# Queries and keys for the scores: a second product by channel, or the token-wise product transposed

## The diff under test

The product by channel goes, and with it its weights (768 columns, both halves). `pairs` stays, and now serves the scores too: ScalarE copies the queries and the keys of each tile of 128 tokens from PSUM into `qkt`, the queries with 16 columns of zeros between the heads (`keep_pairs`); TensorE transposes 128 columns at a time out of `qkt` into the PSUM banks where the product by channel went (`group`). The squares for the norms are taken by GpSimd from `qkt` (`square_pairs`), for batch 0 by ScalarE from PSUM (`first_square_pairs`). VectorE's sums of the squares (`pair_norms`) move behind the next tokens' normalisation. GpSimd clears `qkt` once at the start. The keys' heads stand in another order in the weights, and three multiplications of scales read them by that order.

```diff
@@ -38,12 +38,11 @@
 QK = H * DK
 
 NQ = NG // 2 + 1
-WQ_G, WK_G = (0, 1, 4, 5), (2, 3)
-W_QK = 2 * NQ * P
-W_V = W_QK + 2 * QK
+W_QK, W_V = 0, 2 * QK
+QG = P + DK
+QT = NG * QG + 2 * P
 WA = W_V + H * DV
-FIRST_WEIGHTS = (("in_wv0", slice(W_V, W_V + 512)), ("in_wv1", slice(W_V + 512, WA)), ("in_wp", slice(W_QK, W_V)),
-                 ("in_wq", slice(0, W_QK)))
+FIRST_WEIGHTS = (("in_wv0", slice(W_V, W_V + 512)), ("in_wv1", slice(W_V + 512, WA)), ("in_wp", slice(W_QK, W_V)))
 
 WG0, WU0, WD0, WS0 = 0, NE * P, 2 * NE * P, 3 * NE * P
 WF = WS0 + P
@@ -232,6 +231,7 @@
 
             wah = ab("wah", [P, WA], F32R)
             wal = ab("wal", [P, WA], F32R)
+            qkt = ab("qkt", [P, 2, QT])
             xTh = ab("xTh", [P, L], F32R)
             xTl = ab("xTl", [P, L], F32R)
             sqqk = ab("sqqk", [P, 2, 2 * QK])
@@ -300,6 +300,28 @@
             bs2 = rb("bs2", [K, CT // 2, P])
 
         fxh, fxl, wbc = (fxh0, fxh1), (fxl0, fxl1), (wbc0, wbc1)
+        def q_cols(g):
+            return slice(QG * g - DK * (g % 2), QG * g - DK * (g % 2) + P)
+
+        def k_cols(f):
+            return slice(NG * QG + f * P, NG * QG + (f + 1) * P)
+
+        def q_heads(t):
+            slots = qkt[:, t, 0:NG * QG].rearrange("p (g x) -> p g x", x=QG)[:, :, 0:P]
+            return slots.rearrange("p g (r y) -> p g r y", y=SLOT)[:, :, :, 0:DK]
+
+        def k_heads(t):
+            return qkt[:, t, NG * QG:QT]
+
+        def by_head(x):
+            return x.rearrange("p (g r d) -> p g r d", g=NG, r=HG)
+
+        def k_by_group(x):
+            return x.rearrange("p (f r a) -> p f a r", f=2, r=HG)
+
+        def heads_by_group(x):
+            return x.rearrange("p (f a r) -> p f a r", f=2, a=2)
+
         block = ctx.enter_context(nc.Block())
         x_tiles = x_in.rearrange("(t p) d -> p t d", p=P)
         out_tiles = out.rearrange("(t p) d -> p t d", p=P)
@@ -402,9 +424,17 @@
             g.memset(zero[:, :], 0.0).then_inc(cs("zero"), 1)
             g.memset(gs[:, :, NGRP:], -9.0).then_inc(cs("sel1"), 1)
             g.memset(gr[:, :, TOPG:], -9.0).then_inc(cs("sel1"), 1)
+            g.memset(qkt[:, :, 0:NG * QG], 0.0).then_inc(cs("qkz"), 1)
             g.memset(Fpad[:, :, :], 0.0).then_inc(cs("fpad"), 1)
             g.memset(ind[:, :, :], 0.0).then_inc(cs("ind0"), 1)
             inverse_deviation(0)
+
+            def square_pairs(n, t):
+                pool.wait_ge(A("qkc"), 2 * n + t + 1)
+                pool.wait_ge(A("n2q"), 2 * (n - 1) + t + 1)
+                g.tensor_tensor(by_head(sqqk[:, t, 0:QK]), q_heads(t), q_heads(t), ALU.mult).then_inc(A("sqq"), 1)
+                pool.wait_ge(*freed("qk", n, t))
+                g.tensor_tensor(sqqk[:, t, QK:2 * QK], k_heads(t), k_heads(t), ALU.mult).then_inc(A("sqq"), 1)
 
             def value_scales(n, t):
                 pool.wait_ge(A("rr"), 2 * n + t + 1)
@@ -471,11 +501,14 @@
             first_powers(1)
             pool.wait_ge(A("rr"), 2)
             pool.wait_ge(A("vi"), 2)
-            g.tensor_tensor(vc[:, 1, :], vi[:, 1, :], rr[:, 0, 1, H:2 * H], ALU.mult).then_inc(A("vc"), 2)
+            g.tensor_tensor(heads_by_group(vc[:, 1, :]), heads_by_group(vi[:, 1, :]), k_by_group(rr[:, 0, 1, H:2 * H]), ALU.mult).then_inc(A("vc"), 2)
             scale_values(0, 1)
             for b in range(B):
                 if b + 2 < B:
                     inverse_deviation(b + 2)
+                if b + 1 < B:
+                    square_pairs(b + 1, 0)
+                    square_pairs(b + 1, 1)
                 if b:
                     output_norms(b - 1)
                 if b + 1 < B:
@@ -552,10 +585,18 @@
                 after(act, A("n2v"), 2 * n + t)
                 s.activation(sqv[:, :], v[:, n % 2, t, :], ACT.Square).then_inc(A("sqv"), 1)
 
-            def square_pairs(n, t):
+            def keep_pairs(n, t):
                 act.wait_ge(*full("qk", n, t))
-                after(act, A("n2q"), 2 * (n - 1) + t + 1)
-                s.activation(sqqk[:, t, :], PS[:, bank_of("qk", n, t), :], ACT.Square).then_inc(free_of("qk", n, t), 1)
+                if n:
+                    act.wait_ge(*full("g", n - 1, NQ - 1))
+                    after(act, A("sqq"), 4 * (n - 2) + 2 * t + 2)
+                bank = bank_of("qk", n, t)
+                s.activation(q_heads(t), by_head(PS[:, bank, 0:QK]), ACT.Copy).then_inc(A("qkc"), 1)
+                signal = free_of("qk", n, t) if n else A("qkk0")
+                s.activation(k_heads(t), PS[:, bank, QK:2 * QK], ACT.Copy).then_inc(signal, 1)
+
+            def first_square_pairs(t):
+                s.activation(sqqk[:, t, :], PS[:, bank_of("qk", 0, t), :], ACT.Square).then_inc(free_of("qk", 0, t), 1)
 
             def keep_group(n, j):
                 act.wait_ge(*full("g", n, j))
@@ -634,8 +675,11 @@
             square_values(0, 0)
             keep_values(0, 1, 0)
             keep_values(0, 1, 1)
-            square_pairs(0, 0)
-            square_pairs(0, 1)
+            act.wait_ge(cs("qkz"), 1)
+            for t in range(2):
+                keep_pairs(0, t)
+            for t in range(2):
+                first_square_pairs(t)
             square_values(0, 1)
             keep_group(0, 0)
             keep_group(0, 1)
@@ -648,8 +692,8 @@
                 more, last = n < B, b == B - 1
                 relu(NG * b + 1)
                 if more:
-                    square_pairs(n, 0)
-                    square_pairs(n, 1)
+                    keep_pairs(n, 0)
+                    keep_pairs(n, 1)
                 keep_output(NG * b)
                 if more:
                     keep_values(n, 0, 0)
@@ -849,7 +893,10 @@
                                  AX.X, ALU.add).then_inc(A("n2v"), 1)
 
             def pair_norms(n, t):
-                dve.wait_ge(*freed("qk", n, t))
+                if n:
+                    dve.wait_ge(A("sqq"), 4 * (n - 1) + 2 * t + 2)
+                else:
+                    dve.wait_ge(*freed("qk", 0, t))
                 v_.tensor_reduce(n2[:, n % 3, t, 0:2 * H], sqqk[:, t, :].rearrange("p (h d) -> p h d", d=DK),
                                  AX.X, ALU.add).then_inc(A("n2q"), 1)
 
@@ -1031,9 +1078,6 @@
                 if n + 1 < B:
                     token_stats(n + 1)
                 squares(NG * b + 1)
-                if more:
-                    pair_norms(n, 0)
-                    pair_norms(n, 1)
                 if n + 1 < B:
                     normalise(n + 1)
                 if last:
@@ -1043,6 +1087,9 @@
                     choose_experts(0)
                     combine(0)
 
+                if more:
+                    pair_norms(n, 0)
+                    pair_norms(n, 1)
                 if b:
                     for k in range(NG * q, NG * b):
                         weight_low(k)
@@ -1257,18 +1304,26 @@
                 by_token(n, t, W_QK, bank).then_inc(done, 1)
 
             def group(n, j):
+                for t in range(2):
+                    if j != 1:
+                        pe.wait_ge(A("qkc"), 2 * n + t + 1)
+                    elif n:
+                        pe.wait_ge(*freed("qk", n, t))
+                    else:
+                        pe.wait_ge(A("qkk0"), t + 1)
                 bank, done = turn("g", n, j)
                 for part in range(2):
-                    cols = slice((2 * j + part) * P, (2 * j + part + 1) * P)
-                    last = split3(PS[:, bank, part * L:(part + 1) * L], wah[:, cols], wal[:, cols],
-                                  xTh[:, :], xTl[:, :])
+                    cols = k_cols(part) if j == 1 else q_cols(j + part)
+                    for t in range(2):
+                        last = nc.tensor.transpose(PS[:, bank, part * L + t * P:part * L + (t + 1) * P], qkt[:, t, cols],
+                                                   ident[:, :])
                 last.then_inc(done, 1)
 
             def score(i):
                 if i >= NS:
                     return
                 b, g = divmod(i, NG)
-                jq, q0, k0 = WQ_G[g] // 2, WQ_G[g] % 2 * L, g // 2 * L
+                jq, q0, k0 = g // 2 * 2, g % 2 * L, g // 2 * L
                 pe.wait_ge(*freed("g", b, jq))
                 pe.wait_ge(*freed("g", b, 1))
                 after(pe, A("a"), 2 * i)
@@ -1375,7 +1430,6 @@
             pe.wait_ge(cs("wpl"), 1)
             pairs(0, 0)
             pairs(0, 1)
-            pe.wait_ge(cs("wpl"), 2)
             group(0, 0)
             group(0, 1)
             score(0)
@@ -1602,12 +1656,7 @@
     wq = np.asarray(L0_attn_a_Wq)
     wkv = np.asarray(L0_attn_a_Wkv).reshape(D, H, DK + DV)
     wk, wv = wkv[:, :, :DK], wkv[:, :, DK:]
-    slots = np.zeros((2 * NQ, D, HG, 2, DK), np.float32)
-    for g in range(NG):
-        heads = slice(HG * g, HG * (g + 1))
-        slots[WQ_G[g], :, :, g % 2] = wq.reshape(D, H, DK)[:, heads]
-        slots[WK_G[g // 2], :, :, g % 2] = wk[:, heads]
```

(12 more changed lines are left out.)

## The computation

```
q, k, v = split_heads(layernorm(x) @ Wq), ... @ Wkv
q, k, v = l2norm(q), l2norm(k), l2norm(v)
sim  = einsum('bhid,bhjd->bhij', q, k)
attn = square(relu(sim))
out  = einsum('bhij,bhjd->bhid', attn, v)
out  = tanh_norm(out)                       # tanh(n) * out / n, per head
x = x + out @ Wout
x = x + moe(layernorm(x)); x = x + mix(layernorm(x)); x = x + moe(layernorm(x))
```

## The kernel as it stood

| | |
|---|---|
| time, median of 3 runs | 558.39 us |
| the profiled execution: its time, its span | 556.18 us, 554.2 us |
| TensorE matmul busy | 528.0 us (95%) |
| TensorE weight load busy | 400.8 us (72%) |
| VectorE busy | 425.1 us (77%) |
| ScalarE busy | 372.2 us (67%) |
| GpSimd busy | 331.7 us (60%) |

### Profiler output for the unedited kernel

One profiled execution on the slowest core, in us unless ns is written; L12 is line 12 of the kernel. 1 busy time (PEld: TensorE's weight loads), 2 busy tenths in 40 slices (PEclk: granted clock), 3 DMA queues, 4 the chain that ended last, 5 costly groups with the idle time before them and its releaser, 6 DMA issues.

```text
span 554.2 us, 10167 instructions
## 1 busy us (share of the span) xinstructions
PE 528.0 (95%) x3304; PEld 400.8 (72%) x3304; DVE 425.1 (77%) x1004; ACT 372.2 (67%) x674; POOL 331.7 (60%) x280
## 2 busy tenths in 40 slices
PE   7789799999999997899999999999999999999997
PEld 6455557676666665686878878888888888888874
DVE  5886878888979687669779779779778778777675
ACT  5697758777878875454475865865865865755644
POOL 6655829384855654386466756556556555665563
PEclk9999989999999999999999999999999999999999
DMA  7401010101010104900191760940870951851920
GB/s 217 130 2 29 2 30 1 31 1 30 2 31 1 30 2 130 194 0 2 56 218 37 178 148 18 220 104 15 184 145 11 220 110 30 204 116 47 215 66 19
DMA packets 36099, 44.73 MB, mean 81 GB/s; under 512 B 5456, under 2 KB 18896, under 8 KB 36048
## 3 DMA queue, kind: packets, MB, share of 16 engines
q1 hardware_dynamic: 31360, 42.40, 33.0%
q10 hardware_dynamic: 4688, 1.71, 1.3%
HBM read 40.94 MB, written 3.15 MB: 80 GB/s over the span
## 4 chain that ended last, share of the span: by engine, by line
PE 78%; issue 6%; DVE 6%; POOL 4%; ACT 4%; DMA 1%; SPq 0%; ACTq 0%; DVEq 0%; POOLq 0%
PE PS L1224 75%; POOL hl L505 3%; DVE aT L869 1%; ACT v L546 1%; ACT rl L571 1%; DMA Osb<-wa_dram 1%; DVE n L848 1%; PE PS L1345 1%; PE PS L1359 1%; POOL v L421 1%; POOL vi L461 1%; DVE nmx L881 0%; ACT sqv L553 0%; PE PS L1487 0%; PE PS L1317 0%
## 5 line engine op out<-in xcount | busy, mean ns | idle before, releaser
L505 POOL TENSOR_TENSOR hl<-hb,hh 128x512 fp32r<-128x512 f32 x127 | 164.3, 1295 | 129.1 <-ACT hh L712 127.8
L705 ACT ACTIVATE sil<-PS 128x512 f32<-128x512 f32 (+1 forms) x136 | 80.8, 594 | 82.3 <-PE PS L1224 81.6
L1091 DVE TENSOR_TENSOR PS<-sil,PS 128x512 f32<-128x512 f32 x128 | 88.3, 690 | 58.2 <-PE PS L1224 36.6
L1224 PE MATMUL PS<-fxh,wfh 128*128 128x512 f32 x264 | 104.4, 395 | 2.9 <-issue 1.7
L1224 PE MATMUL PS<-fxl,wfh 128*128 128x512 f32 x264 | 104.0, 394 | 0.0
L1224 PE MATMUL PS<-fxh,wfl 128*128 128x512 f32 x264 | 103.8, 393 | 0.0
L712 ACT ACTIVATE hh<-hb 128x512 fp32r<-128x512 f32 x128 | 80.3, 627 | 30.7 <-DVE hb L1096 26.3
L1096 DVE TENSOR_TENSOR hb<-PS,wbc 128x512 f32<-128x512 f32 x128 | 88.5, 691 | 9.6 <-DMA wbc<-w_dram 2.8
L869 DVE SCALAR_TENSOR_TENSOR aT<-PS,rl 128x1024 f32<-128x1024 f32 x64 | 75.2, 1216 | 14.8 <-ACT rl L571 14.5
L571 ACT ACTIVATE rl<-PS 128x1024 f32<-128x1024 f32 x64 | 62.8, 1049 | 23.5 <-PE PS L1224 23.5
L425 POOL TENSOR_TENSOR sr<-n2o,half 128x32 f32<-128x32 f32 x7 | 37.9, 5421 | 49.2 <-DVE n2o L876 49.2
(11 more groups left out here) (179 smaller groups left out, 911.7 us busy)
## 6 DMA issues: line engine op xcount, KB each, us to landing
wbc<-w_dram SPq DMA_DIRECT2D x48, 512.0 KB, 11.1
wbc<-w_dram SPq DMA_DIRECT2D x32, 128.0 KB, 2.9
wbc<-w_dram SPq DMA_DIRECT2D x16, 256.0 KB, 4.2
wfs<-wf_dram SPq DMA_DIRECT2D x32, 98.0 KB, 2.1
band_dram<-zero SPq DMA_DIRECT2D x16, 80.0 KB, 1.7
band<-band_dram ACTq DMA_DIRECT2D x4, 320.0 KB, 3.0
X<-x_dram SPq DMA_DIRECT2D x1, 896.0 KB, 8.3
Osb<-wa_dram SPq DMA_DIRECT2D x3, 256.0 KB, 4.0
```

The lines of the kernel that those rows point to most:

```text
L505: g.tensor_tensor(hl[:, n % RING, :], hb[:, n % RING, :], hh[:, n % RING, :].bitcast(F32), ALU.subtract).then_inc(F("hl"), 1)
L705: s.activation(sil[0:rows, n % 2, :], PS[0:rows, G0 + n % 2, :], ACT.Silu).then_inc(F("silu"), 1)
L1091: v_.tensor_tensor(PS[:, bank, :], sil[:, n % 2, :], PS[:, bank, :], ALU.mult).then_inc(F("t"), 1)
L1224: return nc.tensor.matmul(o, w, m, start=start, stop=stop)
```

## Timing with the edit

Run time went up by 0.58%.

| | before | after |
|---|---|---|
| time, median of 22 runs each | 558.55 us (555.47 to 562.66) | 561.68 us (558.17 to 565.81) |
| ratio | | 1.0058 (95%: 1.0036 to 1.0079) |
| profiled execution: its time, its span | 556.18 us, 554.2 us | 559.62 us, 557.8 us |
| TensorE matmul busy | 528.0 us | 525.4 us |
| GpSimd busy | 331.7 us | 346.4 us |

What follows compares the result with a forecast made beforehand. The prediction saw TensorE nearly always busy, three engines close behind, and VectorE's chain limiting what steady batches keep. It summed 558.4 - 1.5 (steady batches) + 1.8 (start) to about 558.8 us, 8 in 10 between 553 and 566.

Steps and rivals of the forecast that it cites:

- the sum: Whole kernel: 558.4 us, less 1.5 kept in steady batches, plus 1.8 at the start, given as about 558.8 us.
- the start: Ahead of the first attend: clearing and copies make it longer, counted as 1.8 us in all.
- the 1.5 us that the steady batches were to keep: Five steady batches: about 0.3 us kept in each, 1.5 us in all; the rest of TensorE's saving becomes a wait.
- the low clock: TensorE: longer idle may bring one more stretch of low clock, for 3 to 4 us; not in the 558.8 us.
- 0.8 for the clearing: Start: GpSimd's clearing of 1152 columns precedes what VectorE's first instruction waits for; about 1.2 us, of which 0.8 counted.
- 1 for the copies: Start: four ScalarE copies make the first scores some 1.5 us later, of which the first attend sees about 1.
- The saving on TensorE: Each of 8 batches: 12 transposes replace 18 matmuls, sparing TensorE 0.84 us a batch, 6.7 us in all.
- the end of VectorE's chain: Steady batch: operand of the output factors' transpose, ready at 119.26 us, taken at 119.62; about 0.3 us can be kept.
- The two batches at the start that wait for VectorE's squares: Batches 0 and 1: they already wait for VectorE's squares of the scores, and give nothing.
- ScalarE's longer copies and GpSimd's four squares: Each batch: four copies replace two squares, some 0.5 us more on ScalarE; GpSimd's squares, some 3 us, should just fit.

## Afterwards

### Why the prediction was right or wrong

The prediction was 558.8 us, within 1% of before (553 to 566); the kernel took 561.68 us, 0.6% slower with an interval of 0.4 to 0.8%. The time lies in the range and within 1% of before; the sum was 2.9 us short (its terms, as written, add up to 558.7). Two of its terms missed: the start cost 3.45 us in the profiled executions where 1.8 were summed, and the 1.5 us that the steady batches were to keep did not come.

**Main cause: the start.** The first product with the values came at 26.66 us instead of 23.21, 3.45 us later, and 3.07 us of that were still there at the last such product. The change puts ScalarE's four copies ahead of the squares and of the first kept group (the scores' operands, taken out of PSUM), so TensorE sat idle for 1.78 us ahead of the first scores (1.07 before); its granted clock fell to 0.50 (1.2 GHz) and stayed there from 16 to 26 us. With 30 idle transposes filling TensorE's waits, and nothing else changed, the clock stayed at 1.00 and that product came at 24.54 us: 2.12 of the 3.45 us were the low clock. The whole took 560.46 us with them. The other 1.33 us are the longer start itself. The first product for the values was already 0.47 us late, ahead of any copy (7.92 us against 7.45), and the four copies then took 1.22 us ahead of the first squares. How much of the 1.33 us is GpSimd's clearing of the zero columns is open, since a run with the clearing moved held up VectorE in another place (24.56 us).

How often the low clock strikes is not shown. It is no property of the new start alone: in two other profiled executions, both without the change, the clock fell as well, later and for a shorter time. With a third of the replaced matmuls left out it was 0.50 from 20 to 26 us and the first product with the values came at 25.11 us; with a new order of GpSimd's later work it was 0.50 from 22 to 24 us, and the product came at 23.57 us. So the profiled execution of the kernel before, without such a fall, flatters it. The start also moves by itself: with only GpSimd's later order changed, the new kernel had that product at 27.77 us; its first product for the values had come at 9.43 us. The run times fit the split in size. At each of the six mean granted clocks that runs of both kernels share, the new one took longer, by 0.3 to 1.4 us: at 0.988, for one, 560.23 us (mean of 4) against 558.96 (mean of 6, from a later session). The rest of the 3.1 us goes with the lower clock of the new kernel's runs, 0.984 against 0.988 in the median.

The prediction summed 1.8 us for the start, 0.8 for the clearing and 1 for the copies. The delay without the low clock was 1.33 us, less than that. The clearing took 1.06 us, where about 1.2 was estimated from a row that in proportion gives 1.4. Nor did VectorE's first instruction wait for it: VectorE's four small comparisons into `sel` ran beside it and took 1.67 us instead of 0.67, and the statistics behind them began 0.94 us later. The low clock it named only as a risk beside the sum ("longer idle of TensorE may bring one more stretch of low clock", 3 to 4 us); it came, at 2.12 us in the profiled execution, and belonged in the sum with a share. The Trainium skill, "TensorE: Matmul & The Clock Gate", Part 1, "What's actually happening", says that "the default state is throttled, and activity releases the throttle"; the trace agrees on the activity, as the idle transposes alone turned 0.50 into 1.00 from 16 to 26 us.

**The saving on TensorE: the size was right, its worth was not.** Twelve transposes in place of 18 matmuls were forecast to spare 0.84 us a batch; the stretch with eight of the twelve got shorter by 0.59 us. The prediction had most of it turn into a wait in the steady batches, and 0.3 us a batch kept (1.5 us in all). Nothing was kept: the period was 26.08 us before and 26.09 after. With a third of the replaced matmuls left out of the kernel before, and no other change, it was 26.07 us, and the whole 559.27 us, 0.9998 of before: TensorE's time there was free already.

The step that failed is the end of VectorE's chain. The prediction took it to be the operand of the output factors' transpose, ready 0.36 us before TensorE took it, and so counted about 0.3 us a batch as kept. TensorE did come to that transpose sooner, 0.06 us behind its operand (122.69 and 122.75 us), but VectorE's chain goes on through the next squares to the low half of the next batch's tokens: this frees the PSUM bank that the spreading of the factors needs, 0.10 us ahead of it before the change and after. VectorE's run up to there was 8.81 us before and 8.80 us after, without a gap.

**What VectorE's run holds.** In it the floor of the norms (VectorE raises them to a least value) takes 0.99 us for 0.19, as it ends with GpSimd's scaling of the values. With the scaling put later, the floor took 0.19 us, and the period fell to 25.59 us in the changed kernel (557.44 us in all) and to 25.92 us in the old one (554.66 us). The change is then worth 0.33 us a batch, which still does not pay for its start: the changed kernel stays 2.8 us behind the old one, again with the lower clock of the two (0.9845 against 0.994). The Trainium skill, "SBUF — State Buffer", "Who interferes with whom", says of two engines, VectorE in some forms and GpSimd, that whoever comes first holds the shared ports for the whole instruction and the other blocks; the trace agrees, 0.99 against 0.19 us.

**What held.** The two batches at the start that wait for VectorE's squares gave little: 21.35 us before and 21.36 after for the first, 28.58 and 28.31 for the second. ScalarE's longer copies and GpSimd's four squares fitted in. VectorE's normalisation of two tiles now takes 1.33 us for 0.60 while these squares run, at no cost to the period.

### What to carry to other kernels

Follow a busy engine's list to the operation that frees what the next engine needs, a PSUM bank as much as an operand: two engines at 95% and 77% busy can be equally long in one stretch, and time saved on the busier one is then worth nothing until the other's stretch is cut. At a start, a longer chain costs its own length and, if the matmul engine is left idle, possibly the clock of the next 10 us as well; both belong in the sum. One profiled execution on each side can differ by such a stretch of clock whatever the change does, so compare runs of equal mean clock too. A new operation on GpSimd needs a place where VectorE does nothing that it holds up, as it did the floor here (0.99 us for 0.19).

### What was not expected of the hardware

In the kernel before, 2.10 us of idle time ahead of the second scores left the clock at 1.00 (16 to 26 us); in the kernel after 1.78 us ahead of the first scores came with its fall (TensorE was busy for 0.63 us from 14 to 16 us there, and for 0.93 us before). In these runs neither the wait nor the list of operations tells it beforehand. With a third of the replaced matmuls left out, the old kernel idled 1.75 us ahead of the first scores, and these still ran at 1.00, in 1.15 us. With only GpSimd's later order changed, the old kernel ran the same operations up to the second scores, was busy for 0.99 us from 14 to 16 us and idled the same 2.10 us ahead of them, yet its clock fell, to 0.50 from 22 to 24 us. A clearing by GpSimd, which only writes, still went with longer operations on VectorE beside it: 1.67 us for 0.67 for the four comparisons in the changed kernel, and, with the clearing moved, 0.67 again for these but 1.13 us for 0.60 for the normalisation of two tiles.
